# GpSimd normalises every tile's rows, and two chunks' row scatters are spread over more tiles

### Which function is being tuned?

```python
# x, adj: (128, 128, 128), float32
xn = layernorm(x)
for g, idx in enumerate(GROUPS):          # five groups of 25, 9, 7, 6 and 6 nodes, all within nodes 0..24
    h = graph_conv(xn[:, idx], adj[:, idx][:, :, idx], gW1[g], gb1[g])     # 128 -> 256, relu
    o = graph_conv(h, adj[:, idx][:, :, idx], gW2[g], gb2[g])              # 256 -> 128, relu
    fused[:, idx] += softmax(fusion_w)[g] * o
x = x + fused
t = layernorm(x).reshape(16384, 128)
probs = softmax(t @ Wr + br)              # 8 experts
top_p, top_idx = top_k(probs, 2)
weights = top_p / top_p.sum()
n = layernorm(t)
y[e] = gelu((n * ln_g[e] + ln_b[e]) @ W1[e] + b1[e]) @ W2[e] + b2[e]       # 128 -> 512 -> 128
out = x + sum over the two chosen e of weights * y[e]
```

### What does the change do?

VectorE's normalisation of tiles 31 to 44 and its semaphore are taken out, and GpSimd normalises these tiles too, ahead of each step's output scatter. The 28 row scatters of the fifth chunk go from steps 29 to 40 to steps 29 to 43, and the 10 of the sixth from steps 43 to 52 to steps 45 to 57.

```diff
 END = 44
 SUM_AT = {19: 0, 27: 1, 31: 2, 35: 3, 40: 4}
 NODES_AT = {7 + k: range(76 + 2 * k, 78 + 2 * k) for k in range(12)}
-NODES_AT.update({29 + k: range(100 + 7 * k // 3, 100 + 7 * (k + 1) // 3) for k in range(12)})
-NODES_AT.update({43 + k: range(15 + k, 16 + k) for k in range(10)})
+NODES_AT.update({29 + k: range(100 + 28 * k // 15, 100 + 28 * (k + 1) // 15) for k in range(15)})
+NODES_AT.update({45 + k: range(15 + 10 * k // 13, 15 + 10 * (k + 1) // 13) for k in range(13)})
 NODES_AT.update({END + 14 + k: range(3 * k // 4, 3 * (k + 1) // 4) for k in range(20)})
-SELF = [*range(29, 43)]
...
-        xn_own = sem("xn_own")
...
             pool.sem_inc(row_ready, 2 * 4)
-            pool.sem_inc(xn_tile, len(SELF))
...
-                if t not in SELF:
-                    prepare((t + AHEAD) % RING, (t + AHEAD) // RING, t - 1 if t >= 2 else None)
+                prepare((t + AHEAD) % RING, (t + AHEAD) // RING, t - 1 if t >= 2 else None)
                 if t >= 4:
                     scatter((t - 4) % RING, 2 * t + 1)
...
-            def prepare(t):
-                s = t % RING
-                dve.wait_ge(in_tile[s], 16 * (t // RING + 1))
-                V.tensor_scalar(xnt[t % 4][:, 1:D], prow[s][:, 1:D], prow[s][:, RSTD:RSTD + 1], prow[s][:, NBIAS:NBIAS + 1],
-                                ALU.mult, ALU.add).then_inc(xn_own, 1)
-                dve.wait_ge(xn_own, len([o for o in SELF if o + AHEAD <= t]))
-
-            def by_pool(t):
-                return t + 1 + len([o for o in SELF if o + AHEAD > t])
...
             for t in range(AHEAD):
-                split_high(t, by_pool(t))
+                split_high(t, t + 1)
...
                     dve.wait_ge(xt_ready, t + 1)
-                    if t in SELF:
-                        prepare(t + AHEAD)
-                    split_high(t + AHEAD, by_pool(t + AHEAD))
+                    split_high(t + AHEAD, t + AHEAD + 1)
```

### Where does the old version spend its time?

The page is one execution under the profiler, slowest core; times in us unless marked ns, Lnnn a source line. Parts: engine busy times, 40 slices in busy tenths (PEclk is TensorE's granted clock), DMA queues, the critical chain, the costliest instruction groups (busy, mean ns, idle before and its releaser), DMA issues.

```text
span 735.4 us, 27134 instructions
## 1 busy us (share of the span) xinstructions
PE 642.7 (87%) x9273; PEld 603.9 (82%) x9273; DVE 571.8 (78%) x1792; ACT 521.0 (71%) x1076; POOL 417.7 (57%) x515
## 2 busy tenths in 40 slices
PE   1858432898999998999979899999999999999994
PEld 1635132788999997998969899999999999999994
DVE  5697960799866689879978999888887787778774
ACT  3863562767566666657767868888888888888883
POOL 4177761035756423477778668886755554564562
PEclk9977557899999999999999999999999999999997
DMA  9994498655576964886876756896844444645320
GB/s 264 259 233 181 153 337 247 216 154 169 148 183 199 170 152 122 227 204 171 236 178 215 213 168 180 288 358 227 320 131 122 123 138 131 215 138 158 102 88 15
DMA packets 107370, 138.52 MB, mean 188 GB/s; under 512 B 26320, under 2 KB 82648, under 8 KB 107024
## 3 DMA queue, kind: packets, MB, share of 16 engines
q1 hardware_dynamic: 88896, 114.18, 52.5%
q0 software_dynamic: 16000, 21.33, 10.9%
q10 hardware_dynamic: 2384, 1.86, 1.1%
HBM read 206.52 MB, written 32.75 MB: 325 GB/s over the span
## 4 chain that ended last, share of the span: by engine, by line
PE 67%; DVE 13%; POOL 8%; issue 5%; DMA 3%; ACT 1%; SPq 1%; POOLq 0%; DVEq 0%; ACTq 0%
PE bank L1163 9%; PE bank L1162 8%; PE bank L1164 8%; PE bank L1178 8%; PE bank L1179 8%; PE bank L1177 8%; POOL pay_rows L627 7%; PE bank L995 4%; PE bank L983 3%; DVE split_w L1658 2%; PE bank L1072 2%; PE bank L1173 2%; DVE stat L1288 2%; PE bank L1006 1%; PE bank L970 1%
## 5 line engine op out<-in xcount | busy, mean ns | idle before, releaser
L666 POOL DMA_INDIRECT out<-pay x156 | 175.2, 1123 | 186.0 <-DVE pay L1653 107.8
L847 ACT ACTIVATE pay<-bank 128x512 f32<-128x512 f32 x312 | 187.4, 601 | 109.0 <-PE bank L1164 105.2
L1658 DVE SCALAR_TENSOR_TENSOR split_w<-pay,split_w 128x512 f16<-128x512 f32 x312 | 215.3, 696 | 55.2 <-ACT split_w L852 53.9
L852 ACT ACTIVATE split_w<-pay 128x512 f16<-128x512 f32 x312 | 194.5, 624 | 0.0
L627 POOL DMA_INDIRECT pay_rows<-pay,slot x128 | 134.4, 1050 | 44.3 <-issue 36.0
L1162 PE MATMUL bank<-pay,stage 128*128 128x128 f16 x728 | 134.0, 220 | 1.2 <-DVE split_w L1658 1.2
L1163 PE MATMUL bank<-pay,stage 128*128 128x128 f16 x728 | 134.3, 222 | 0.0
L1164 PE MATMUL bank<-pay,stage 128*128 128x128 f16 x728 | 133.5, 219 | 0.0
L1178 PE MATMUL bank<-stage,split_w 128*128 128x128 f16 x728 | 131.8, 220 | 0.0
L1179 PE MATMUL bank<-stage,split_w 128*128 128x128 f16 x728 | 131.8, 220 | 0.0
L1177 PE MATMUL bank<-stage,split_w 128*128 128x128 f16 x728 | 131.7, 219 | 0.0
(11 more groups left out here) (227 smaller groups left out, 1651.4 us busy)
## 6 DMA issues: line engine op xcount, KB each, us to landing
stage<-w_blocks SPq DMA_DIRECT2D x182, 544.0 KB
split_w<-w_blocks SPq DMA_DIRECT2D x130, 544.0 KB
pay<-pay_rows SPq DMA_DIRECT2D x158, 66.5 KB
w_blocks<-split_w SPq DMA_DIRECT2D x8, 512.0 KB
out<-pay POOLq DMA_INDIRECT x156
stage<-in_L_ffn_W SPq DMA_DIRECT2D x1, 2048.0 KB
stage<-in_L_ffn_W SPq DMA_DIRECT2D x4, 512.0 KB, 10.6
pay_rows<-pay,slot POOLq DMA_INDIRECT x128, 3.4
```

Source lines behind the costliest of these rows:

```text
L666: nc.gpsimd.indirect_dma_start(out=out_rows, out_offset=bass.IndirectOffsetOnAxis(ap=prow[s][:, TOKEN:TOKEN + 1].bitcast(I32), axis=0), in ...
L847: nc.scalar.activation(hid[v % 4], hid_bank[v % 3][:, :], ACT.Gelu, scale=1.0 / S4096).then_inc(gelu_ready, 1)
L852: nc.scalar.activation(hh[v % 4], hid[v % 4], ACT.Copy, scale=S64).then_inc(high_ready, 1)
L1658: V.scalar_tensor_tensor(out=hl[v % 4], in0=hid[v % 4], scalar=S64, in1=hh[v % 4], op0=ALU.mult, op1=ALU.subtract).then_inc(split_ready, 1)
```

### What were the times without the change?

| | |
|---|---|
| median of 3 runs | 737.52 us |
| lowest, highest | 736.49, 738.22 us |
| the profiled execution | 737.1 us, span 735.4 us |
| TensorE busy | 642.7 us, 87% |
| VectorE busy | 571.8 us, 78% |
| ScalarE busy | 521.0 us, 71% |
| GpSimd busy | 417.7 us, 57% |
| VectorE's share of the chain that ended last | 13% |
| GpSimd's share of that chain | 8% |

### Faster or slower?

Slower: a run takes 1.3% more time than it did.

The changed kernel took 746.56 us in the median of 4 runs (745.99 to 748.10), against 737.0 us before (736.09 to 738.22, 4 runs). The ratio is 1.0132, with a 95% interval of 1.0110 to 1.0154. The forecast was 741.3 us with a range of 736.5 to 745.5 us: the direction was right, the size was not, and the time lies above the range. The mean granted TensorE clock of the profiled execution is 0.941 in both kernels, so the clock does not make the difference.

The account below looks back on a forecast made before the run. The prediction took GpSimd, without room from about tile 37, to bound the changed stretch. Seven more normalisations, 5.3 us, less 1.3 us made about 4 us more: 741.3 us, range 736.5 to 745.5 us.

Parts of the forecast that it names:

- from step 36 on GpSimd has no room: Steps 36 to 46: GpSimd's timeline is back to back from 349.91 to 375.18 us, already holding the pipeline for about 4 us.
- the 4.9 us taken off VectorE: 14 normalisations of 0.35 us leave VectorE, ahead of a wait for GpSimd; the 4.9 us are mostly lost.
- the thinner scatters of steps 29 to 35: Steps 29 to 35 carry 13 row scatters instead of 16, which pays for the normalisations given to GpSimd there.
- about 1 us: Perhaps 1 us of slack on either side comes back where single steps no longer carry three scatters or, later, one each.
- its sum of about 4 us: Whole kernel: 5.3 us of added normalisations less 1.3 us, about 4 us more.
- the row scatters from step 36 up to the normalisation of step 46: Both orders have 15 row scatters there, so the new one only has seven normalisations more.
- the delay at the normalisation of step 46: GpSimd's row of step 46, made at 384.79 us before, was to come near 390 us.
- seven of 0.75 us, 5.3 us: Step 36 to the normalisation of step 46: seven more normalisations with issue gaps, all where GpSimd is back to back.
- the load of tile 48: It waits for the fifth chunk's scatters; the last moves from step 40 to 43, so the load is nearly held too.

### Why the forecast had the direction right and the size wrong

**What was right.** The forecast said that from step 36 on GpSimd has no room, that VectorE waits for its normalisations there, and that the 4.9 us taken off VectorE would be lost ahead of that wait. The waits and the loss came: VectorE is busy 564.4 us instead of 571.8 (4.9 us of it are the 14 normalisations), but its waits for GpSimd's normalisations between 364 and 393 us grew from 3.4 to 10.8 us. By tile 43 all tiles ran 6.1 us later (measured from tile 40), by tile 46 6.8 us, and the kernel took 746.56 us instead of 737.0 (ratio 1.0132, 95% interval 1.0110 to 1.0154). The place was off by two steps: at the output scatter of step 38 (354.70 us) GpSimd still waited 1.41 us for VectorE, so only what stands behind that scatter delays VectorE.

**The main cause** is what GpSimd has to issue ahead of the normalisations that VectorE waits for, those of steps 40, 41, 43 and 44. Row scatters of the fifth chunk that used to be issued by step 40 now stand in steps 41, 42 and 43, two in each, where there were none, none and one of the sixth chunk. With the fifth chunk's scatters alone put back the kernel took 740.87 us against 738.13 (ratio 1.0036, 1.0004 to 1.0068). With only the last two of them moved from step 43 to step 44, behind the normalisation of tile 46, it took 743.69 us (ratio 1.0078 instead of 1.0132), and the delay at tile 50 fell from 6.9 to 3.9 us. The timeline gives the same sum. From the end of step 38's output scatter to the start of tile 46's normalisation GpSimd took 21.4 us before (357.13 to 378.54 us) and 28.5 us after (356.18 to 384.70 us). The 7.1 us between them are four row scatters more, about 1.43 us each with the gap (an estimate from the pair between 372.60 and 375.46 us), and four normalisations more, 0.38 us each as worked out below, 7.2 us together.

**The step that failed: the spread was counted as nearly free.** The forecast took the thinner scatters of steps 29 to 35, 13 instead of 16, as what pays for the normalisations there, and the spreads as giving back about 1 us (1.3 us in its sum of about 4 us). With the spreads alone, and all 14 normalisations left on VectorE, the kernel took 744.99 us against 737.65 (ratio 1.0089, 1.0054 to 1.0125) and was 4.4 us late at tile 50. The forecast counted the row scatters from step 36 up to the normalisation of step 46, and there both orders have 15. But GpSimd had idle time up to step 38 (in the kernel with the spreads alone its output scatters waited 8.5 us for VectorE between 326 and 375 us, 2.3 us before). From the row scatters of step 38 to the normalisation of step 44 the count is 12 instead of 8: scatters taken out of the idle time are not saved but put off to where there is none.

**The tile that was looked at was the wrong one.** The forecast read the delay at the normalisation of step 46, which came at 388.83 instead of 384.79 us, 4.0 us late and close to its sum. VectorE's last wait is for that of step 44, at 384.70 instead of 378.54 us, 6.2 us late. Behind it VectorE has work of its own on the seventh chunk (386.56 to 391.12 us), and GpSimd has no row scatter in steps 44 and 45 where it had one in each, so GpSimd catches up while VectorE stays late.

**The normalisations were sized too high at their place.** The forecast put seven of 0.75 us, 5.3 us, into steps 36 to 46. Measured with the spreads in both kernels, the seven of steps 36 to 42 are worth 1.8 us at tile 46 and 2.5 us at tile 50. The timeline shows two reasons. Three of the seven stand ahead of step 38's output scatter, where GpSimd waited for VectorE anyway. And each of the other four adds less than 0.75 us: with a normalisation between them, the output scatter starts 0.68 us after the end of the row scatter ahead of it (375.46 to 376.14 us); without one, in steps 39 to 42 of the kernel before, it started 0.30 us after (359.66 to 359.96 us). That is 0.38 us each, 1.5 us for four.

**That the sum came near one of the parts is chance.** The move of all 14 normalisations alone made 741.55 us, ratio 1.0057 (1.0024 to 1.0089), about the size that was forecast for the whole. But it is made otherwise: 7.7 us late at tile 43, of which 3.4 us came back by tile 50, since steps 41 and 42 carry no row scatters there.

**The late load did not matter.** The forecast named the load of tile 48, which waits for the last scatter of the fifth chunk. GpSimd waited 0.73 us for it in the changed kernel. With that scatter made later still, it waited 3.09 us, and the kernel took 743.69 us, less than the changed one.

**What was not foreseen at all** are 3.2 us behind tile 66. Between tiles 66 and 82, where the seventh chunk's rows are scattered by an unchanged program, the pace of TensorE was 2.92 us per tile before. In the changed kernel four tiles take 12.30 us on GpSimd (480.50 to 492.80 us), 3.08 us per tile, and VectorE waits for it 10.8 us from 464 to 505 us, against 0.6 us before. The three kernels with only one of the spreads or with none keep the old pace; the three others with both grow by 1.2 to 2.2 us there, as this one does. Why both are needed to bring about the slower rhythm is open, and as each kernel was profiled once, it is not shown that a kernel always or never falls into it. Open too is the last 1.1 us, between tiles 82 and 92: it is in six of the seven kernels against the one profile of the kernel before, with either part of the change, and only the one with the fifth chunk's scatters put back is without it.

### What carries over to other kernels?

An engine that serves another in program order delays it by all that it issues ahead of the one operation that the other waits for. Put optional work behind that operation, and early, where the serving engine idles; spreading a load evenly over more steps makes things worse, as it did here, when the steps that it is taken from had idle time and those that it is moved to have none. To size such a change, list the serving engine's work from its last idle time up to each awaited operation, before and after, and take the largest delay among them, not that of one later tile. Count only from that idle time on: the same 15 scatters hid the four that mattered.

### What did the hardware show that was not expected?

The same cycle of GpSimd work has two rhythms. Per four tiles it is four normalisations, four output scatters and three row scatters. In the kernel with the sixth chunk put back, which keeps TensorE's pace, four tiles take 479.96 to 491.64 us, 11.68 us; its GpSimd timeline:

```profile
479.96 0.47 POOL L659 TENSOR_SCALAR pay<-pay 128x127 f32<-128x127 f32 x1
...
482.18 0.95 POOL L626 DMA_INDIRECT pay_rows<-pay,slot  x1 [0.30 <-DVE pay L1656]
483.17 0.99 POOL L659 TENSOR_SCALAR pay<-pay 128x127 f32<-128x127 f32 x1
...
486.67 0.70 POOL L659 TENSOR_SCALAR pay<-pay 128x127 f32<-128x127 f32 x1
```

In the changed kernel the same four take 12.30 us:

```profile
480.50 1.03 POOL L658 TENSOR_SCALAR pay<-pay 128x127 f32<-128x127 f32 x1
...
483.05 1.30 POOL L625 DMA_INDIRECT pay_rows<-pay,slot  x1 [0.30 <-issue]
```

A row scatter takes 1.30 us in the slower rhythm, nearly every time, and 0.96 us in the other. That makes the difference: the three row scatters take 3.88 us instead of 2.87, while the four normalisations take 2.42 us instead of 2.63 and the four output scatters 4.23 instead of 4.42. The gaps between GpSimd's operations are at most 0.31 us in both, so it has no slack that could take this up. Why the row scatters take longer is open.

The normalisations have long and short forms in both rhythms. In the slower one a normalisation that follows an output scatter directly takes 1.03 us, and any other 0.46 us. The long one stands beside VectorE's pair of splits with two inputs, whose first part starts at 479.93 us and whose last ends at 481.22 us, while that normalisation runs from 480.50 to 481.53 us. The short one at 484.40 us stands where VectorE is idle. VectorE's line there, in the changed kernel:

```profile
479.93 1.29 DVE L1644 SCALAR_TENSOR_TENSOR split_w<-pay,split_w 128x512 f16<-128x512 f32 x2
```

The Trainium skill, page "SBUF — State Buffer", section "SBUF: two separate sides", says that VectorE and GpSimd share a pair of ports which one holds for a whole instruction, and that a VectorE operation with two inputs from SBUF takes part in this against a GpSimd operation that reads SBUF. The lengthened normalisation, 1.03 instead of 0.47 us, agrees with that; that the port lengthens it was not isolated by a run here, and the faster rhythm has such normalisations too (0.99 and 0.70 us), so they are not what makes the other one slow.
